# Bias product of the last experts with 128 rows in place of 4, their first two hidden layers in the attention's drain, residual prepared beforehand

## The edit

The routing weights (`combT`) get 128 rows in place of 4; all are set to zero by GpSimd at attention step 16, and the 4 real rows are written as before. The bias moves into the first 4 rows of `bo` (128x256), whose own values are no longer needed by then, over zeros, and is loaded at attention step 48. Gelu, weighting and split of the first two expert steps move into the drain, and the first down product no longer waits for the attention's sum. The residual gets its share of `y` at steps 4 and 6 of a chunk, and one operation per half then adds the experts' sum; for the first half it starts once the first two of four token tiles are done.

```diff
+BIAS_LOAD = 3 * RH
-             sb("combT", [MOE, T]), ...
+             sb("combT", [P, T]), ...
 # attention_sp
+        if n == BIAS_LOAD:
+            sp.wait_ge(s.pad, 4)
+            sp.dma_start(m.bo[0:MOE, :], io["b_b2"]).then_inc(s.b2_in, DMA)
 # attention_act, attention_dve: at the end of each step n
+        first_hidden_act(k, m, moe, s, n)
+        first_hidden_dve(k, m, moe, s, ring, n)
 # attention_pool
+        if n == LATE_BIAS + 1:
+            pool.memset(m.combT[:, :], 0.0).then_inc(s.pad)
+        if n == BIAS_LOAD - 2:
+            pool.wait_ge(s.with_bo, NCHUNK)
+            pool.memset(m.bo[:, :], 0.0).then_inc(s.pad)
 # moe_sp
-    sp.dma_start(w.b2[:, :], io["b_b2"]).then_inc(s.b2_in, DMA)
 # moe_pe, down(n)
         if n == 0:
-            pe.wait_ge(s.y_added, 2 * NCHUNK)
             pe.wait_ge(s.b2_in, DMA)
...
+            elif chunk:
+                pe.wait_ge(s.y_added, 2 * NCHUNK)
...
-                pe.matmul(out, m.combT[:, tok], w.b2[:, :], start=t % 2 == 0, ...)
+                pe.matmul(out, m.combT[:, tok], m.bo[:, :], start=t % 2 == 0, ...)
...
+            if e == MOE - 1 and mb == MB - 1 and t == 1:
+                last.then_inc(s.half_down)
+def first_hidden_act(k, m, w, s, n):
+    at = n - B_STEPS - 2
+    if at == 0:
+        k.nc.scalar.wait_ge(s.gate_in, 2 * DMA)
+        expert_act(k, m, s, 0)          # Gelu
+    if at == 1:
+        expert_act(k, m, s, 1)
+        hidden_high(k, w, s, 0)
+    if at == 2:
+        hidden_high(k, w, s, 1)
+def first_hidden_dve(k, m, w, s, ring, n):
+    at = n - B_STEPS - 2
+    if at == 0:
+        hidden_weighted(k, m, w, s, ring, 0)
+    if at == 1:
+        hidden_weighted(k, m, w, s, ring, 1)
+        hidden_low(k, w, s, 0)
+    if at == 2:
+        hidden_low(k, w, s, 1)
 # moe_dve, at the end of a chunk
-                dve.tensor_tensor(pair(half), pair(half), banks[base + half]..., ALU.add)
-                dve.scalar_tensor_tensor(out(half), pair(half), k.gates[:, 3:4], out(half), ALU.mult, ALU.add).then_inc(s.moe_added)
+                dve.scalar_tensor_tensor(rows, banks[base + half]..., k.gates[:, 3:4], rows, ALU.mult, ALU.add).then_inc(s.moe_added)
 # moe_dve, at steps 4 and 6 of a chunk
+            dve.scalar_tensor_tensor(rows, m.y[chunk][:, 2 * half:2 * half + 2, :], k.gates[:, 3:4], rows, ALU.mult, ALU.add).then_inc(s.gated_y)
```

More of the change, by code:

```diff
@@ L1721, in block_memory @@
     return m(values, first, work[:, 2:, :], work, xs, ys, qk, vw, *small, *newton, Norm(*second, sb("second_rows", [P, CHUNK, D])), *routing, columns,
-             sb("combT", [MOE, T]), [pair(f"expert{i}", [P, MOE, DK, MW]) for i in range(2)], [sb(f"act{i}", [P, BANK]) for i in range(2)])
+             sb("combT", [P, T]), [pair(f"expert{i}", [P, MOE, DK, MW]) for i in range(2)], [sb(f"act{i}", [P, BANK]) for i in range(2)])
 def attention_memory(k, stack, m):
@@ L1739, in block_semaphores @@
                "gate_exps gate_left gate_weights comb comb_turned comb_copied "
-               "w_hi w_lo up_sums acted weighted hidden_hi hidden_lo down_sums moe_added out_stored")
+               "w_hi w_lo up_sums acted weighted hidden_hi hidden_lo down_sums half_down gated_y moe_added out_stored")
     return s, {n: [k.sem(f"b_{n}{i}") for i in range(count)] for n, count in
@@ L1895, in store_moe_comb @@
     k.nc.sync.wait_ge(s.comb_copied, chunk + 1)
-    k.nc.sync.dma_start(k.io["b_comb_rows"][:, cols], m.combT[:, cols]).then_inc(ring["comb_stored"][chunk], DMA)
+    k.nc.sync.dma_start(k.io["b_comb_rows"][:, cols], m.combT[0:MOE, cols]).then_inc(ring["comb_stored"][chunk], DMA)
 def load_moe_comb(k, comb, ring, chunk):
@@ L1972, in gate_act @@
         act.wait_ge(s.comb_turned, chunk + 1)
-        act.copy(m.combT[:, cols], bank[0:MOE, :]).then_inc(s.comb_copied)
+        act.wait_ge(s.pad, 3)
+        act.copy(m.combT[0:MOE, cols], bank[0:MOE, :]).then_inc(s.comb_copied)
 def gate_dve(k, m, s, chunk, piece, bank):
@@ L2162, in attention_pe, with attention_act @@
             project(n - 5)
-def attention_act(k, m, w, s, ring, before, cells):
+def attention_act(k, m, w, s, ring, before, cells, moe):
     act, banks, own = k.nc.scalar, k.banks, k.act_steps
@@ L2230, in attention_act, with attention_dve @@
                 gate_act(k, m, s, chunk, piece, banks[V])
+        first_hidden_act(k, m, moe, s, n)
         last_cells_act(k, cells, before, n)
-def attention_dve(k, m, w, s, ring, before, cells):
+def attention_dve(k, m, w, s, ring, before, cells, moe):
     dve, banks, own = k.nc.vector, k.banks, k.dve_steps
@@ L2360 @@
 EARLY = 2
+Y_GATED_AT = 4, 6
 def late_piece(n):
@@ L2370, in moe_memory @@
     halves = lambda name, shape: [sb(f"{name}_{half}", shape, F32R) for half in ("hi", "lo")]
-    m = namedtuple("m", "combs b2 hidden hidden_split")
-    return m([sb(f"comb{chunk}", [P, MOE, BANK]) for chunk in range(1, NCHUNK)], sb("b2", [MOE, D]), [sb(f"hidden{i}", [P, BANK]) for i in range(2)], [halves(f"hidden{i}", [P, BANK]) for i in range(3)])
+    m = namedtuple("m", "hidden hidden_split combs")
+    combs = [sb(f"comb{chunk}", [P, MOE, BANK]) for chunk in range(1, NCHUNK - 1)]
+    hidden = [sb(f"hidden{i}", [P, BANK]) for i in range(2)], [halves(f"hidden{i}", [P, BANK]) for i in range(3)]
+    return m(*hidden, combs + [sb(f"comb{NCHUNK - 1}", [P, MOE, BANK])])
 def moe_sp(k, m, w, s, ring):
@@ L2423, in down @@
             if e == 0 and mb == 0:
-                pe.matmul(out, m.combT[:, tok], w.b2[:, :], start=t % 2 == 0, stop=False, skip_group_check=True)
+                pe.matmul(out, m.combT[:, tok], m.bo[:, :], start=t % 2 == 0, stop=False, skip_group_check=True)
             last = product(pe, out, [v[:, t * P:(t + 1) * P] for v in w.hidden_split[n % 3]], [v[:, e, mb, :] for v in m.experts[1]],
                            False, e == MOE - 1 and mb == MB - 1)
+            if e == MOE - 1 and mb == MB - 1 and t == 1:
+                last.then_inc(s.half_down)
         last.then_inc(s.down_sums)
@@ L2436, in moe_pe, with expert_act, hidden_high, hidden_weighted @@
             down(n - MOE_LAG)
+def expert_act(k, m, s, n):
+    (_, e, mb), i, act = MOE_STEPS[n], n % 2, k.nc.scalar
+    act.wait_ge(s.up_sums, n + 1)
+    if n >= 2:
+        act.wait_ge(s.weighted, n - 1)
+    act.activation(m.acts[i][:, :], k.banks[i][:, :], ACT.Gelu, bias=m.b1[:, e, mb:mb + 1]).then_inc(s.acted)
+def hidden_high(k, w, s, n):
+    act = k.nc.scalar
+    act.wait_ge(s.weighted, n + 1)
+    if n >= 3:
+        act.wait_ge(s.down_sums, n - 2)
+    act.copy(w.hidden_split[n % 3][0][:, :], w.hidden[n % 2][:, :]).then_inc(s.hidden_hi)
+def hidden_weighted(k, m, w, s, ring, n):
+    (chunk, e, _), i, dve = MOE_STEPS[n], n % 2, k.nc.vector
+    dve.wait_ge(s.acted, n + 1)
+    dve.wait_ge(ring["comb_in"][chunk], MOE * DMA)
+    if n >= 2:
+        dve.wait_ge(s.hidden_lo, n - 1)
+    comb = w.combs[chunk - 1] if chunk else m.first_work
+    dve.tensor_tensor(w.hidden[i][:, :], m.acts[i][:, :], comb[:, e, :], ALU.mult).then_inc(s.weighted)
+def hidden_low(k, w, s, n):
+    dve, (hi, lo) = k.nc.vector, w.hidden_split[n % 3]
+    dve.wait_ge(s.hidden_hi, n + 1)
+    dve.tensor_tensor(lo[:, :], w.hidden[n % 2][:, :], hi[:, :].bitcast(F32), ALU.subtract).then_inc(s.hidden_lo)
+def first_hidden_act(k, m, w, s, n):
[17 more added lines that the diff above has]
+        hidden_low(k, w, s, 1)
 def moe_act(k, m, w, s, ring):
     act, banks = k.nc.scalar, k.banks
[L2442 to L2452, removed]
     for n in range(len(MOE_STEPS) + MOE_LAG):
@@ L2455, in moe_act @@
             gate_act(k, m, s, LATE, late_piece(n), banks[2])
[L2456 to L2461, removed]
+        if EARLY < n <= len(MOE_STEPS):
+            hidden_high(k, w, s, n - 1)
         if EARLY <= n < len(MOE_STEPS):
-            activate(n)
+            expert_act(k, m, s, n)
 def moe_dve(k, m, w, s, ring):
@@ L2472, in moe_dve @@
             gate_dve(k, m, s, LATE, late_piece(n), banks[2])
[L2473 to L2485, removed]
+        if EARLY < n <= len(MOE_STEPS):
+            hidden_low(k, w, s, n - 1)
+        if EARLY <= n < len(MOE_STEPS):
+            hidden_weighted(k, m, w, s, ring, n)
         if n >= MOE_LAG and (n - MOE_LAG + 1) % (MOE * MB) == 0:
@@ L2488, in moe_dve @@
             base = 4 + 2 * (chunk % 2)
-            dve.wait_ge(s.down_sums, n - MOE_LAG + 1)
-            pair = lambda half: m.y[chunk][:, 2 * half:2 * half + 2, :]
-            out = lambda half: k.resid[:, chunk * CHUNK + 2 * half:chunk * CHUNK + 2 * half + 2, :]
             for half in range(2):
-                dve.tensor_tensor(pair(half), pair(half), banks[base + half][:, :].rearrange("p (b n) -> p b n", b=2), ALU.add).then_inc(k.dve_steps.tick())
-            for half in range(2):
-                dve.wait_ge(k.dve_steps.sem, k.dve_steps.n - 1 + half)
-                dve.scalar_tensor_tensor(out(half), pair(half), k.gates[:, 3:4], out(half), ALU.mult, ALU.add).then_inc(s.moe_added)
```

(22 more changed lines are left out.)

## The program it belongs to

```python
def _moe(h, w_gate, we1, be1, we2, be2):
    x = h.reshape(-1, d)                       # 2048 x 256
    raw = jax.nn.softmax(x @ w_gate, axis=-1)  # 4 experts
    top_vals, top_idx = jax.lax.top_k(raw, 2)
    w = jax.nn.softmax(top_vals, axis=-1)
    comb = jnp.zeros((t, E), x.dtype).at[jnp.arange(t)[:, None], top_idx].add(w)
    hmid = jax.nn.gelu(jnp.einsum('td,edi->tei', x, we1) + be1[None], approximate=False)
    eout = jnp.einsum('tei,eid->ted', hmid, we2) + be2[None]
    return jnp.einsum('te,ted->td', comb, eout).reshape(b, s, d)

n = _layernorm(x)                          # n: input of the last block
h = n + _attention(_layernorm(n, ...), ...)
x = x + jnp.tanh(g_ffn[1]) * (h + _moe(_layernorm(h, ...), ...))
```

## Baseline

| what | value |
|---|---|
| median of 3 runs | 1669.97 us (1667.47 to 1673.83) |
| the profiled execution's own time | 1668.78 us |
| its span in the trace | 1667.5 us |
| mean granted TensorE clock | 0.971 of full |
| TensorE (PE) busy | 1583.8 us, 95% of the span |
| VectorE (DVE) busy | 1096.7 us, 66% |
| ScalarE (ACT) busy | 988.2 us, 59% |
| GpSimd (POOL) busy | 657.5 us, 39% |

### Profiler output for the unedited kernel

One profiled execution on the slowest core, in us unless ns is written; L12 is line 12 of the kernel. 1 busy time (PEld: TensorE's weight loads), 2 busy tenths in 40 slices (PEclk: granted clock), 3 DMA queues, 4 the chain that ended last, 5 costly groups with the idle time before them and its releaser, 6 DMA issues.

```text
span 1667.5 us, 30393 instructions
## 1 busy us (share of the span) xinstructions
PE 1583.8 (95%) x10956; PEld 1263.5 (76%) x10956; DVE 1096.7 (66%) x2085; ACT 988.2 (59%) x2013; POOL 657.5 (39%) x580
## 2 busy tenths in 40 slices
PE   5699999699999999999998998899999999999998
PEld 3256565378888888888886456788888888889787
DVE  5888886478644446444446577988778778776455
ACT  4488888445433335333334766777877777776543
POOL 3333333133435343333332035676464466644000
PEclk8699999799999999999999999999999999999899
DMA  7556664254343433333330013334444344342220
GB/s 221 178 183 200 197 206 150 86 143 114 99 117 103 116 102 112 105 110 109 108 89 4 9 51 124 117 116 126 132 134 134 121 165 151 130 143 65 58 51 26
DMA packets 111046, 196.22 MB, mean 118 GB/s; under 512 B 16721, under 2 KB 59541, under 8 KB 108073
## 3 DMA queue, kind: packets, MB, share of 16 engines
q1 hardware_dynamic: 110802, 194.27, 38.2%
q10 hardware_dynamic: 96, 0.01, 0.0%
HBM read 167.64 MB, written 25.73 MB: 116 GB/s over the span
## 4 chain that ended last, share of the span: by engine, by line
PE 53%; issue 21%; POOL 12%; DVE 8%; ACT 4%; DMA 1%; POOLq 0%; SPq 0%; DVEq 0%; ACTq 0%
POOL e_hidden L1080 12%; PE bank L68 8%; PE bank L69 8%; PE bank L70 8%; PE bank L283 4%; PE bank L321 4%; PE bank L307 3%; PE bank L2127 3%; PE bank L2095 3%; PE bank L2117 1%; PE bank L1385 1%; PE bank L1384 1%; PE bank L1395 1%; ACT b_turned L2201 1%; DVE b_straight L2290 1%
## 5 line engine op out<-in xcount | busy, mean ns | idle before, releaser
L1080 POOL TENSOR_TENSOR e_hidden<-e_gated,e_comb_wide 128x512 f32<-128x512 f32 x132 | 211.3, 1601 | 343.3 <-DVE e_gated L1045 327.8
L917 ACT CAST e_hidden_hi<-e_hidden 128x512 fp32r<-128x512 f32 x132 | 82.0, 621 | 315.4 <-POOL e_hidden L1080 315.4
L1036 DVE TENSOR_TENSOR e_hidden_lo<-e_hidden,e_hidden_hi 128x512 fp32r<-128x512 f32 x132 | 98.1, 744 | 212.0 <-ACT e_hidden_hi L917 212.0
L70 PE MATMUL bank<-e_x_hi,e_weights_lo 128*128 128x512 f32 x520 | 206.8, 398 | 0.0
L68 PE MATMUL bank<-e_x_hi,e_weights_hi 128*128 128x512 f32 x520 | 205.8, 396 | 0.7 <-ACT e_comb_rows L877 0.7
L69 PE MATMUL bank<-e_x_lo,e_weights_hi 128*128 128x512 f32 x520 | 205.7, 396 | 0.0
L2201 ACT ACTIVATE b_turned<-bank,b_swap_bias 64x512 f32<-64x512 f32 x256 | 174.9, 683 | 32.3 <-PE bank L70 28.0
L528 DVE TENSOR_REDUCE a_negmax<-bank 128x2 f32<-128x512 f32 x256 | 164.8, 683 | 32.2 <-PE bank L283 31.4
L2339 POOL TENSOR_TENSOR b_turned<-b_turned,b_rope_q 128x512 f32<-128x512 f32 x64 | 83.0, 1297 | 182.6 <-ACT b_turned L2201 182.6
L424 ACT ACTIVATE a_exp<-bank 128x512 f32<-128x512 f32 x256 | 143.9, 596 | 18.3 <-PE bank L307 9.5
L68 PE MATMUL bank<-e_weights_hi,e_hidden_hi 128*128 128x256 f32 (+1 forms) x528 | 147.8, 280 | 1.7 <-DVE e_hidden_lo L1036 1.7
(11 more groups left out here) (335 smaller groups left out, 4089.1 us busy)
## 6 DMA issues: line engine op xcount, KB each, us to landing
e_comb_wide<-e_combT SPq DMA_DIRECT2D x130, 256.0 KB, 4.0
e_raw<-in_e_weights SPq DMA_DIRECT2D x64, 384.0 KB, 4.4
b_qk_hi<-b_qk_parts SPq DMA_DIRECT2D x64, 256.0 KB, 2.7
b_qk_lo<-b_qk_parts SPq DMA_DIRECT2D x64, 256.0 KB, 3.0
a_qs<-a_q_parts SPq DMA_DIRECT2D x48, 192.0 KB
a_ks<-a_k_parts SPq DMA_DIRECT2D x48, 192.0 KB
b_qk_parts<-columns SPq DMA_DIRECT2D x32, 256.0 KB, 3.1
b_vw_hi<-b_v_parts SPq DMA_DIRECT2D x16, 512.0 KB, 3.9
```

Source lines behind the costliest of these rows:

```text
L70: return pe.matmul(out, w_lo, x_hi, start=False, stop=stop, skip_group_check=True)
L1036: dve.tensor_tensor(lo[rows, :], m.hidden[at % 2][rows, :], hi[rows, :].bitcast(F32), ALU.subtract).then_inc(s.hidden_lo)
L1080: pool.tensor_tensor(m.hidden[i][rows, :], m.gated[i][rows, :], m.comb_wide[u % E_RING][rows, chunk * BANK:(chunk + 1) * BANK], ALU.mult). ...
```

## A guess before measuring

TensorE was taken to bound this stretch, busy but for one gap. Gains of 3.4 + 5.2 + 2.5 + 1.9 = 13.0 us, less about 1 us, gave 12 us: 1658 us forecast, range 1653 to 1666.

## On the chip

New time over old: 0.9898, so faster.

The changed kernel takes 1650.92 us (median of 4 runs, 1648.95 to 1658.40) beside 1669.21 us before (4 runs): a ratio of 0.9898, 95% interval 0.9877 to 0.9919, so 18.3 us less, or 13.5 to 20.5 by the interval. That is faster than the predicted range of 1653 to 1666 us allowed.

A forecast was written before the change was run, and what follows sets the result against it.

The forecast's parts named there:

- the products themselves should take as long as before, since 256 columns pass either way: Bias products on TensorE: going from 4 to 128 rows was to leave their own time unchanged.
- the sum of 13.0 us: All gains forecast before deductions: 3.4 us gap, 5.2 and 2.5 us clock, 1.9 us end of kernel.
- the deductions: Ahead of the attention sum: about 1 us lost to two GpSimd memsets and the longer vector queue.
- the third chunk's clock: Third chunk, behind four 4-row products without a gap: 2.5 us lost to lower clock, gone if 128 rows hold it.
- the gap: TensorE's wait between attention's last product (second up product after the change) and first bias product: 3.4 us gone.
- The clock: TensorE at 1.2 of 2.4 GHz: 5.2 us lost in first chunk, 2.5 in third; both go if 128 rows hold.
- The tail: After the last product: one vector operation left of four, 1.9 us saved.
- the rival: Gelu among last heads on ScalarE delays final projection, opening a low-clock gap: about 1680 us; chance of slower 0.04.

## Afterwards

### Why the prediction was wrong

**Main cause of the outcome.** About half of the gain or somewhat more comes from the height of the bias product. With 128 rows put alone into the kernel before, the kernel took 1657.69 us beside 1668.14 us (ratio 0.9943, 0.9920 to 0.9965), 10.5 us less of 18.3; with 4 rows put back into the changed kernel it took 1659.49 us, 8.6 us more than 1650.92. In the single traces the 128 rows alone made the four chunks 12.7 us shorter, where the whole change made the span 19.3 us shorter. The rows act in two ways. A 4-row product between 128-row products keeps its own weight load and the next one from overlapping the running product: 1.17 us from tile to tile in place of 0.79, 0.39 us for each of 16 tiles, 6.2 us, of which the changed kernel shows 5.0, mostly because in its first chunk TensorE waits for VectorE instead, 0.61 us in one place. And behind 4-row products TensorE's granted clock can fall, or stay low, at 1.2 of 2.4 GHz: with 4 rows put back into the changed kernel it fell in all four chunks, without any gap, and that cost 6.2 us there against 64 rows, with which it fell in none. That is one trace each; in the kernel before, the clock fell without a gap in the third chunk alone, and why there and not in the second and fourth stays open.

**The step that failed: "the products themselves should take as long as before, since 256 columns pass either way".** This put the bias products' own gain at nothing. The count of columns is right, but it leaves out the loads between products. A pair went from 0.62 to 0.43 us at full clock. The row that told so was in the trace of before: 0.36 us of idle time of the weight load in front of the 4-row load, and 0.33 us behind it, at full clock. This term of zero should have been 5.0 us: at full clock the four chunks of the changed kernel took 102.2 us with 64 rows, which wait like 4, and 97.2 us with 128. With it the sum of 13.0 us (ahead of the deductions) becomes 18.0 us. The traces differ by 19.3: the third chunk's clock cost 0.55 us more than forecast, the gap 0.16 us more, and 0.51 us is an earlier start of the stretch that means nothing (below). The term could not show in the prediction's own reckoning, which took the chunks of the kernel before against each other: all four carried the slow loads, so that the differences priced the clock alone. The third chunk gave back 4.59 us in place of 2.5, and the second and fourth, forecast at nothing for this, 1.37 and about 1.5 us.

**The Trainium skill on it.** The Trainium skill, "TensorEngine Tiling (Array Packing)", section Key Properties, states that changing the tiling mode, not just the tile, drains TensorE; its section Available Configurations lists modes of 128, 64 and 32 rows. The traces fit this if a product of 4 or 64 rows runs in one of the smaller modes and one of 96 rows in the full one, which no trace shows as such: 4 and 64 rows cost 0.39 us a tile, 96 rows nothing, and four 4-row products set together cost 0.41 us once in place of 1.55.

**The gap.** Forecast: 3.4 us between the second up product and the bias product go. Measured: from the start of that up product to the bias product 3.56 us less. Right. With the rows changed alone the gap stayed, at 3.39 us; which of the early bias load, the dropped wait for the attention's sum and the early hidden layers closes it was not tried one by one.

**The clock.** Forecast: lost behind the gap (5.2 us in the first chunk) and again in the third without a gap, both to go with 128 rows. The granted clock after is 1.00 in all four chunks. With 64 rows, slow loads and full clock, the two chunks took 28.80 and 25.80 us where the kernel before took 34.02 and 28.85: 5.22 and 3.05 us. Right in size for the first, 0.55 us too small for the third. But the first chunk's loss was put down to the gap: with 128 rows and the gap left in place the clock still fell behind the gap, to rise within some 4 us, where with 4 rows it took some 12 (one trace each). The rows alone, with the gap in place, account for 5.19 of the 5.80 us that the first chunk gave back.

**The tail.** Forecast 1.9 us by three vector operations fewer behind the last product. Measured in traces: 0.64 us by the first addition starting while TensorE finishes (the fourth chunk against that with 128 rows alone), and 1.27 us behind it (before against after), 1.91 us. Right.

**The deductions and the rival.** About 1 us was taken off for GpSimd's zeroing and the longer vector queue; it doesn't show: the second up product began 0.51 us earlier, not later. Kernels that share all of the code up to there began the bias product between 1546.5 and 1548.4 us, so neither sign means anything. The feared jam, Gelu among the last heads holding up the final projection, didn't come: ScalarE was idle there for 3.01 us before, and the table load of 1.28 us and a Gelu of 0.69 us fitted in.

**The range.** Its lower end of 1653 us had room for 5 us more gain than the middle of 1658. The missing term of 5.0 us took all of it, and the deduction of 1 us that didn't show and the 0.55 us of the third chunk's clock came on top.

### What to carry to other kernels

A product of few rows among products of 128 rows is not cheap because it is small: look in the timeline for weight loads that start only behind the product before them, on both sides of it, and price each change of height, not the product. If rows of zeros can be set up outside the path, make the product as tall as its neighbours (beside 128 rows, 96 were enough here and 64 were not), or set the small ones side by side so that the height changes twice, not at each; here the clock then still fell in two chunks of four, and the kernel took 1653.20 us in place of 1650.92. When stretches of one kernel are compared with each other, the difference prices only what differs between them: a cost that all of them carry stays unseen.

### What the runs showed of the hardware that was not expected

- In the changed kernel the granted clock fell four times out of four behind four 4-row pairs with down products between them, TensorE busy 4.00 of 4.00 us, and in two chunks of four with the 4-row pairs side by side; in the kernel before in one of the three chunks without a gap ahead. It never fell with 64, 96 or 128 rows in the same place where no gap stood ahead of them. One profile each; what decides between a fall and none with 4 rows stays open.
- Products of 96 rows overlap with products of 128 rows as if they had 128 (median pass 379 ns each); 64 rows cost what 4 rows cost, 0.62 to 0.63 us a pair.
- The load of a bias product's weights took 184 ns with 4 rows and 189 ns with 128: what it costs to load hardly changes with rows here; when it starts does.
